# Image 0 normalised straight from PSUM into both partition halves, its tents stored by even and odd pieces

## The diff under test

For image 0 alone: the statistics are taken from PSUM, the sums of the groups are computed for both halves of the partitions, and ScalarE and VectorE write the normalised rows from PSUM into both halves (the other images keep GpSimd's pass and the copy by DMA). Its tents are computed in two halves, `h`=0 for the even pieces and `h`=1 for the odd ones. The first two pieces' tents are written by the sync queue, each with a semaphore of its own that the load of the piece waits for; those of pieces 2 to 7 and the offsets are written by ScalarE's queue. The copies of image 1 to the upper partitions and to DRAM are issued behind the load of piece 1. The order on TensorE, VectorE and ScalarE ahead of the first turn changes as shown.

```diff
         return self.rows(b).rearrange("c (q h r) w -> c q h (r w)", h=2, r=BR)[:, :, h, :]
+    def upper_rows(self, b, h):
+
+        rows = self.img[C:P, b % 2, HALO - 1:HALO - 1 + H, :]
+        return rows.rearrange("c (q h r) w -> c q h (r w)", h=2, r=BR)[:, :, h, :]
+
     def load(self, sync, b):
         sync.dma_start(self.tok[:, b, :, :], self.x_blk[b]).then_inc(self.s_x[min(b, 2)], 16)
     def second_half(self, sync, b):
         sync.wait_ge(self.s["pn"], b + 1)
-        sync.dma_start(self.img[C:P, b % 2, HALO - 1:HALO - 1 + H, :], self.rows(b)).then_inc(self.s_up[b % 2], 16)
+        if b == 0:
+            sync.wait_ge(self.s["raw_lo"], 1)
+        else:
+            sync.dma_start(self.img[C:P, b % 2, HALO - 1:HALO - 1 + H, :], self.rows(b)).then_inc(self.s_up[b % 2], 16)
         sync.dma_start(self.images[b].rearrange("c (h w) -> c h w", w=W), self.rows(b)).then_inc(self.s_img[b % 2], 16)
     def keep_tents(self, sync, b):
...
             sync.dma_start(place[:, :, PW:], self.tents[32 * j:32 * j + K * K, :, PW:]).then_inc(self.s_near, 16)
             sync.dma_start(place[:, :, 0:PW], self.tents[32 * j + K * K:32 * j + OCH, :, 0:PW]).then_inc(self.s_near, 16)
+    def first_tents(self, eng, h):
+
+        eng.wait_ge(self.s["t_ok"] if h else self.s_half, 1)
+        for rows, columns in ((slice(0, K * K), slice(PW, KINDS * PW)), (slice(K * K, OCH), slice(0, PW))):
+            eng.dma_start(self.near[0, h, :, columns], self.tents[rows, h, columns]).then_inc(self.s_first[h], 16)
+
+    def other_tents(self, eng):
+        eng.wait_ge(self.s["t_ok"], 1)
+        for j in range(1, 4):
+            place = self.near[0, 2 * j:2 * j + 2].rearrange("h a n -> a h n")
+            eng.dma_start(place[:, :, PW:], self.tents[32 * j:32 * j + K * K, :, PW:]).then_inc(self.s_near, 16)
+            eng.dma_start(place[:, :, 0:PW], self.tents[32 * j + K * K:32 * j + OCH, :, 0:PW]).then_inc(self.s_near, 16)
+
     def tents_kept(self, eng, b):
-        eng.wait_ge(self.s_near, 16 * 8 * (b + 1))
+        eng.wait_ge(self.s_near, 16 * (8 * b + 6))
+        if b == 0:
+            for h in range(2):
+                eng.wait_ge(self.s_first[h], 32)
     def to_channels(self, pe, b):
...
             eng.tensor_copy(self.half_rows(b, h), src).then_inc(self.s["raw_hi"], 1)
     def statistics(self, dve, b):
-        dve.wait_ge(self.s["raw_lo"], b + 1)
-        dve.wait_ge(self.s["raw_hi"], b + 1)
-        for n in range(2):
+        if b == 0:
+            dve.wait_ge(self.s["x_t"], 1)
+            for h in range(2):
+                dve.bn_stats(self.st[:, h, :], self.psum[C * h:C * h + C, 0, :]).then_inc(self.s["st"], 1)
+        else:
+            dve.wait_ge(self.s["raw_lo"], b + 1)
+            dve.wait_ge(self.s["raw_hi"], b + 1)
+        for n in range(2 if b > 0 else 0):
             dve.bn_stats(self.st[:, n, :], self.rows(b)[:, 16 * n:16 * n + 16, :].rearrange("c h w -> c (h w)")
                          ).then_inc(self.s["st"], 1)
         dve.wait_ge(self.s["st"], 2 * b + 2)
...
         dve.bn_aggr(self.mv[:, :], self.st[:, :, :]).then_inc(self.s["mv"], 1)
     def group_place(self, b):
-        return self.psum[0:C, self.bank(b) + (1 if b == 1 else 0), 0:3]
+        return self.psum[0:C, self.bank(b) + (1 if b < 2 else 0), 0:3]
     def group_sums(self, pe, b):
         grp = self.group_place(b)
         pe.wait_ge(self.s["mv"], b + 1)
+        if b == 0:
+            top = self.psum[C:P, 1, 0:3]
+            pe.matmul(top[:, 0:2], self.cst("same")[0:C, 0:C], self.mv[:, :], start=True, stop=True)
+            pe.matmul(top[:, 2:3], self.cst("diff")[0:C, 0:C], self.mv[:, 0:1], start=True, stop=True)
         pe.matmul(grp[:, 0:2], self.cst("same")[0:C, 0:C], self.mv[:, :], start=True, stop=True)
         pe.matmul(grp[:, 2:3], self.cst("diff")[0:C, 0:C], self.mv[:, 0:1], start=True, stop=True).then_inc(self.s["grp"], 1)
     def scales(self, dve, b):
-        gs = self.gs
+        gs = self.gs if b == 0 else self.gs[0:C]
         dve.wait_ge(self.s["grp"], b + 1)
         if b > 0:
             dve.wait_ge(self.s["pn"], b)
-        dve.tensor_copy(gs[:, 0:3], self.group_place(b)).then_inc(self.s["gcp"], 1)
+        if b == 1:
+            dve.wait_ge(self.s["raw_lo"], 1)
+        dve.tensor_copy(gs[:, 0:3], self.psum[:, 1, 0:3] if b == 0 else self.group_place(b)).then_inc(self.s["gcp"], 1)
         dve.wait_ge(self.s["gcp"], b + 1)
         dve.scalar_tensor_tensor(gs[:, 3:4], gs[:, 2:3], gs[:, 2:3], gs[:, 1:2],
                                  ALU.mult, ALU.add).then_inc(self.s["vv"], 1)
     def normalise(self, pool, b):
-        gs = self.gs
+        gs = self.gs if b == 0 else self.gs[0:C]
         pool.wait_ge(self.s["vv"], b + 1)
         pool.sem_inc(self.s_past, 1)
         pool.tensor_scalar(gs[:, 3:4], gs[:, 3:4], GN_EPS, None, ALU.add).then_inc(self.s["rs1"], 1)
         pool.wait_ge(self.s["rs1"], b + 1)
-        pool.tensor_tensor(gs[:, 4:5], gs[:, 3:4], self.cst("half")[0:C, 0:1], ALU.pow).then_inc(self.s["rstd"], 1)
+        pool.tensor_tensor(gs[:, 4:5], gs[:, 3:4], self.cst("half")[0:P if b == 0 else C, 0:1], ALU.pow).then_inc(self.s["rstd"], 1)
+        if b == 0:
+            return
         pool.wait_ge(self.s["rstd"], b + 1)
         pool.tensor_scalar(self.rows(b), self.rows(b), gs[:, 0:1], gs[:, 4:5], ALU.subtract, ALU.mult).then_inc(self.s["pn"], 1)
+
+    def shift_out(self, dve):
+        gs = self.gs
+        dve.wait_ge(self.s["rstd"], 1)
+        dve.scalar_tensor_tensor(gs[:, 5:6], gs[:, 0:1], -1.0, gs[:, 4:5], ALU.mult, ALU.mult).then_inc(self.s["nmr"], 1)
+
+    def normalise_odd(self, dve):
+
+        gs, src = self.gs, self.psum[C:P, 0, :].rearrange("c (q n) -> c q n", n=P)
+        dve.tensor_scalar(self.half_rows(0, 1), src, gs[C:P, 0:1], gs[C:P, 4:5], ALU.subtract, ALU.mult
+                          ).then_inc(self.s["raw_hi"], 1)
+        dve.tensor_scalar(self.upper_rows(0, 1), src, gs[C:P, 0:1], gs[C:P, 4:5], ALU.subtract, ALU.mult
+                          ).then_inc(self.s["pn"], 1)
+
+    def normalise_even(self, act):
+
+        gs, src = self.gs, self.psum[0:C, 0, :].rearrange("c (q n) -> c q n", n=P)
+        act.wait_ge(self.s["pad0"], 1)
+        act.wait_ge(self.s["nmr"], 1)
+        act.activation(self.upper_rows(0, 0), src, ACT.Identity, bias=gs[0:C, 5:6], scale=gs[0:C, 4:5])
+        act.activation(self.half_rows(0, 0), src, ACT.Identity, bias=gs[0:C, 5:6], scale=gs[0:C, 4:5]
+                       ).then_inc(self.s["raw_lo"], 1)
     def offsets(self, pe, b):
         img, ow_pair, ow_last = self.img, self.ow_pair, self.ow_last
         u, offP = b % 2, self.psum[:, 0, 0:2 * P]
         pe.wait_ge(self.s["pn"], b + 1)
-        pe.wait_ge(self.s_up[u], 16 * (b // 2 + 1))
+        if b == 0:
+            pe.wait_ge(self.s["raw_lo"], 1)
+        else:
+            pe.wait_ge(self.s_up[u], 16 * (b // 2 + u))
         for n, kx in enumerate((1, 0, 2)):
             a, z = max(0, 1 - kx), min(W, W + 1 - kx)
             for j in range(4):
...
         act.activation(self.offT[:, :, :], self.psum[:, 0, 0:2 * P].rearrange("p (h q) -> p h q", h=2), ACT.Identity,
                        bias=self.ob[:, 0:1]).then_inc(self.s["off_sb"], 1)
+    def first_distances(self, dve):
+        kinds = self.cst("kinds").rearrange("p (k n) -> p k n", k=KINDS)
+        dve.wait_ge(self.s["off_sb"], 1)
+        for h in range(2):
+            dve.tensor_tensor(self.tents[:, h, :].rearrange("p (k n) -> p k n", k=KINDS),
+                              self.offT[:, h, :].unsqueeze(1).to_broadcast([P, KINDS, PW]), kinds,
+                              ALU.add).then_inc(self.s["t_raw"] if h else self.s_dist, 1)
+        dve.tensor_reduce(self.mx[:, 0:1], self.offT[:, :, :], AX.XY, ALU.max,
+                          apply_absolute_value=True).then_inc(self.s["mx"], 1)
+
     def distances(self, dve, b):
         kinds = self.cst("kinds").rearrange("p (k n) -> p k n", k=KINDS)
         if b > 0:
...
             act.wait_ge(self.s["t_abs"], b + 1)
             act.activation(now, now, ACT.Relu, bias=1.0, scale=-1.0).then_inc(self.s["t_ok"], 1)
+
+    def first_tent(self, act, h):
+        now = self.tents[:, h, PW:]
+        act.wait_ge(self.s["t_raw"] if h else self.s_dist, 1)
+        act.activation(now, now, ACT.Abs).then_inc(self.s["t_abs"] if h else self.s_near_abs, 1)
+        act.wait_ge(self.s["t_abs"] if h else self.s_near_abs, 1)
+        act.activation(now, now, ACT.Relu, bias=1.0, scale=-1.0).then_inc(self.s["t_ok"] if h else self.s_half, 1)
     def largest_of_all(self, dve):
         dve.wait_ge(self.s["mx"], B)
...
         def load_piece(sync, q):
             b, p = divmod(q, PIECES)
-            if p == 0:
+            if b == 0 and p < 2:
+                sync.wait_ge(prep.s_first[p], 32)
+            elif p == 0 or q == 2:
                 prep.tents_kept(sync, b)
             if q >= STG:
                 sync.wait_ge(f["w_ok"], K * (q - STG + 1))
...
```

(44 more changed lines are left out.)

## The computation

```python
# x: (8, 32, 32, 64) float32; 8 images, 64 channels
x = x + deform_conv(group_norm(x))      # 3x3 deformable convolution, offsets by a plain 3x3 convolution
t = x.reshape(8, 1024, 64)
t = t + causal_attention(layer_norm(t)) # one head of 64
t = t + expert_ffn(layer_norm(t))       # 32 experts, each takes its 8 best tokens
# in deform_conv, of the normalised image:
offsets = conv3x3(xn, offset_w) + offset_b          # 2 x 9 values per pixel
val = bilinear(xn, y + ky + dy, x + kx + dx)        # zero outside of the image
out = einsum("bhwkc,kcf->bhwf", val, kernel) + bias
```

## Baseline

| | |
|---|---|
| median of 3 runs | 514.88 us (513.55 to 520.61) |
| profiled execution | 514.03 us, its span 512.1 us |
| TensorE matmuls busy | 426.3 us (83%) |
| VectorE busy | 314.8 us (61%) |
| ScalarE busy | 277.6 us (54%) |
| GpSimd busy | 150.5 us (29%) |
| HBM | 141 GB/s over the span |
| granted TensorE clock | 0.953 |

### One profiled run, no edit

The page is one execution under the profiler, slowest core; times in us unless marked ns, Lnnn a source line. Parts: engine busy times, 40 slices in busy tenths (PEclk is TensorE's granted clock), DMA queues, the critical chain, the costliest instruction groups (busy, mean ns, idle before and its releaser), DMA issues.

```text
span 512.1 us, 13478 instructions
## 1 busy us (share of the span) xinstructions
PE 426.3 (83%) x5733; PEld 295.7 (58%) x5733; DVE 314.8 (61%) x450; ACT 277.6 (54%) x462; POOL 150.5 (29%) x105
## 2 busy tenths in 40 slices
PE   2521984989999999999999999999998995892691
PEld 1210662756776676667667776766676664460561
DVE  3215554855878688768867885877597646424422
ACT  1032454266756766686667567756765652451411
POOL 3600002510464074409423840654033202301000
PEclk9999998689999999999999999999999999796797
DMA  9749979778696779568776959595877076000008
GB/s 238 139 97 219 220 145 210 184 157 186 152 206 132 169 160 232 125 144 198 175 160 140 221 121 208 140 219 111 188 163 158 3 156 202 2 1 4 4 3 165
DMA packets 31826, 75.02 MB, mean 146 GB/s; under 512 B 21453, under 2 KB 23309, under 8 KB 25421
## 3 DMA queue, kind: packets, MB, share of 16 engines
q1 hardware_dynamic: 26942, 72.06, 62.9%
q10 hardware_dynamic: 4816, 2.01, 1.6%
HBM read 64.95 MB, written 7.01 MB: 141 GB/s over the span
## 4 chain that ended last, share of the span: by engine, by line
PE 72%; DMA 9%; DVE 5%; ACT 5%; POOL 2%; issue 2%; SPq 2%; ACTq 0%; POOLq 0%; DVEq 0%
PE psum L989 19%; PE psum L869 9%; PE psum L956 8%; PE psum L884 8%; PE psum L896 7%; DMA stage<-near 7%; PE psum L999 3%; PE psum L260 2%; PE psum L267 2%; PE psum L904 2%; PE psum L938 2%; PE psum L945 2%; DVE wring L785 1%; PE psum L918 1%; SPq L601 1%
## 5 line engine op out<-in xcount | busy, mean ns | idle before, releaser
L785 DVE TENSOR_TENSOR wring<-stage 96x640 f32<-96x640 f32 x192 | 162.4, 890 | 37.8 <-ACT stage L634 28.9
L989 PE MATMUL psum<-wring,zring 96*64 96x160 f32 (+4 forms) x1728 | 130.7, 294 | 1.5 <-DVE wring L785 1.1
L989 PEld LDWEIGHTS psum<-wring,zring 96*64 96x64 f32 x1728 | 106.3, 141 | 26.3 <-issue 22.5
L749 DVE TENSOR_REDUCE negmax<-psum 128x1 f32<-128x256 f32 (+3 forms) x64 | 52.5, 821 | 47.5 <-PE psum L869 46.8
L956 PE MATMUL psum<-kern,img 64*32 64x192 f32 x1536 | 60.1, 350 | 24.7 <-ACT wA L1443 17.1
L641 ACT ACTIVATE zring<-psum 96x768 f32<-96x768 f32 x64 | 51.3, 802 | 29.7 <-PE psum L956 29.7
L679 ACT ACTIVATE prob<-psum,negmax 128x256 f32<-128x256 f32 (+3 forms) x64 | 50.4, 789 | 25.1 <-DVE negmax L749 24.2
L660 ACT ACTIVATE pT<-psum 128x512 f32<-128x512 f32 (+2 forms) x96 | 46.1, 485 | 30.9 <-PE psum L884 30.8
L956 PEld LDWEIGHTS psum<-kern,img 64*32 64x32 f32 x1536 | 30.2, 111 | 45.7 <-ACT wA L1443 17.4
L869 PE MATMUL psum<-keys,asked 64*128 64x128 f32 (+3 forms) x240 | 52.9, 483 | 3.9 <-DVE asked L745 3.9
L245 POOL TENSOR_SCALAR gs<-gs 64x1 f32<-64x1 f32 x8 | 2.3, 286 | 175.2 <-DVE gs L237 175.2
(11 more groups left out here) (137 smaller groups left out, 475.4 us busy)
## 6 DMA issues: line engine op xcount, KB each, us to landing
stage<-near SPq DMA_DIRECT2D x192, 288.0 KB, 5.6
wring<-in_w SPq DMA_DIRECT2D x1, 2080.0 KB
tok<-in_x SPq DMA_DIRECT2D x8, 256.0 KB, 5.7
img<-img SPq DMA_DIRECT2D x8, 256.0 KB, 3.2
images<-img SPq DMA_DIRECT2D x8, 256.0 KB, 3.8
stage<-in_w SPq DMA_DIRECT2D x1, 2048.0 KB
near<-tents SPq DMA_DIRECT2D x32, 45.0 KB
shifts<-offT SPq DMA_DIRECT2D x8, 128.0 KB, 6.7
```

The lines of the kernel that those rows point to most:

```text
L749: dve.tensor_reduce(negmax[:, t:t + 1], wide(t, a), AX.XY, ALU.max, negate=True).then_inc(s["mx"], 1)
L785: dve.tensor_tensor(rows[:, ky, :, place], stage[0:KX, q % STG, ky, 1:, :], stage[0:KX, q % STG, ky, 0, :].unsqueeze(1).to_broadcast([KX, ...
L989: ins = pe.matmul(psum[C * e:C * e + C, 2 + half, (lo % 16) * W:(lo % 16 + n) * W], zring[0:KX, q % ZRING, i % 2 * 2 + e, ky * C:(ky + 1) ...
```

## Forecast, written ahead of the run

The start was taken as bound by image 0's dependent chain, then by weight transfers: piece 0 about 10 us sooner, about 4 us given back, the rest some 6 to 7 us sooner; 508.2 us, range 503.8 to 512.5.

## On the chip

The kernel now needs 1.9% less time.

The changed kernel takes 506.20 us (median of 10 runs, 504.95 to 518.55) against 516.79 us for the kernel before, in executions on the same chip (median of 10). The ratio is 0.9807, 95% interval 0.9755 to 0.9859: about 1.9% faster. Two further comparisons of the same two kernels gave 506.61 against 515.25 us, ratio 0.9825 (0.9771 to 0.9879), and 514.14 against 515.51 us, ratio 0.9916 (0.9858 to 0.9974).

What follows compares the result with a forecast made beforehand.

Steps and rivals of the forecast that it cites:

- The step up to the offsets: Image 0's chain, statistics and normalising from PSUM: offsets start 5.5 to 6.7 us sooner.
- the late weights: Weights TensorE waits for before the offsets: if they land only near 13.6 us, the lower figure, 5.5 us, holds.
- The step from the offsets to the first load: Half the distances and tent passes, two writes instead of eight, ahead of the first load: about 4.2 us saved.
- What the transfers give back: Moved copies, tents and offsets share the DMA engines with the first turn's pieces: about 4 us lost at 215 GB/s.
- That the start's gain moves the end with it: TensorE is full only from about 105 us on, so the end moves too, except where transfers take it back.
- The way to a slower time: Ahead of the second turn: image 1's rows and tents late, TensorE longer at its lower clock, about 518 us.

## Review

### Why the prediction was right

The forecast was 508.2 us, about 6.7 us less than before; the changed kernel took 506.2 us, a ratio of 0.9807 (0.9755 to 0.9859), so some 10 us less. The main cause is the one forecast: the chain of dependent steps ahead of the first load of weights is 9.66 us shorter (the load is issued at 24.17 instead of 33.83 us), and in the executions compared nearly all of it reaches the end: the span is 503.4 instead of 512.1 us, and both took about 53 us from the last attention's result to the end. What was mis-sized is the part given back. That the median fell inside the forecast range is in part luck: in a third comparison it was 514.1 us against 515.5 (ratio 0.9916, 0.9858 to 0.9974), above the range's upper end of 512.5, as seven of its ten executions took 512 to 520 us.

- *The step up to the offsets, forecast 5.5 to 6.7 us.* Measured 5.41 (offsets start at 13.53 instead of 18.94 us), just below the lower end, but for another reason than the late weights that the forecast named, which had landed by 11 us. TensorE waited for ScalarE's second pass, whose end was at 13.4 us; VectorE's two passes were done at about 12.2. ScalarE's load of its table, 1.28 us, which the forecast took out of the chain, did not go: it had stood ahead of the raw copy and moved ahead of the first normalising pass, where it is on the chain again. The passes took 0.77 to 0.82 us, not 0.6 to 0.7. The Trainium skill, "ScalarE: Activation LUTs", section "What ACT_TABLE_LOAD costs", gives about 1283 ns for the load whatever the set; the trace agrees with 1.28 us.
- *The step from the offsets to the first load, forecast 4.2 us.* Measured 4.25 (9.35 becomes 5.10). With the tents made whole again the first load came 4.27 us later, and the ratio to the kernel before was 0.9903 (0.9860 to 0.9945), where the changed kernel had 0.9825 in the same comparison. So about half of the gain is that of normalising from PSUM together with the new order on the engines, which was not tried alone, and half that of the split. The split alone, in the kernel before, brought the first load 4.08 us forward; its time, ratio 0.9954 (0.9907 to 1.0000), did not settle how much of that lasted.
- *What the transfers give back, forecast about 4 us.* The writes moved beside the transfers of the pieces (an image's weights come in eight of them) were to cost their bytes at 215 GB/s. This is the term that was wrong. Piece 7 was still 8.50 us sooner, so 0.9 us of piece 0's 9.36 had been given back, and at the last attention the distance was 8.9 us. The moved transfers are 0.82 MB by the trace, not 0.9. With 0.38 MB of them, all writes to DRAM, left out, pieces 0 and 7 came within 0.24 us of where they had been: these writes cost the pieces nothing. The forecast took 98% busy at 215 GB/s for a full set of DMA engines; with the writes beside the pieces they moved 235 GB/s. What shows is a gap of 5.2 to 5.7 us instead of 4.0 between pieces 1 and 2, in the kernels that issue the second image's copy to the upper partitions there, and about half of it was made up before piece 7. That it is this copy was not shown by moving it alone.
- *That the start's gain moves the end with it.* Held, where TensorE's clock ahead of the second turn was alike: the first half of image 1's convolution leaves PSUM at 113.5 instead of 122.7 us, and from there to the last attention all ten profiled executions, of all the kernels, take 336.3 to 337.2 us.
- *The way to a slower time: the gap ahead of the second turn grows, as image 1's rows and tents come late, and TensorE works longer at its lower clock.* Its cause did not come about: image 1's tents are written from 58.4 us on instead of 67.25. Its effect did in part. In another execution of the changed kernel, of 507.67 us, whose first load was even 10.4 us sooner, TensorE had a granted clock of 0.73 instead of 0.81 from piece 7 to image 1's convolution, was busy 47.8 instead of 44.4 us with the same matmuls, and that convolution left PSUM at 116.3 us: 6.4 us sooner than before, not 9.2. Why the clock came back later there is open.
- *A rival that was not in the prediction: the scaled product wA, for which TensorE waits ahead of its first turn, taken out of PSUM before instead of behind the first column tents.* TensorE starts its turn much sooner with it, and with the line put back the median rose to 513.5 us. But a second time the kernels with and without it took 514.0 and 514.1 us, and that line alone, in the kernel before, gave a ratio of 0.9996 (0.9972 to 1.0019). Nothing shows it to be part of the cause. Why eight of its twelve executions took over 513 us the first time is open.

### What to carry to other kernels

Where a pipeline is full from an early point on, microseconds taken from the dependent chain that fills it can come out at the end nearly one for one, however little the busy shares change: here 9.66 us at the first load were 9.2 at the second image's convolution, but 10.4 us were only 6.4 in an execution where TensorE's clock came back later. A busy share of 98% of the DMA engines doesn't show that other transfers will push them back: leave the bytes out once and see whether anything moves, as nothing did here with 0.38 MB. When an operation is taken off ScalarE's start, look where the table load in front of it goes; here it moved to the activation that then came first, onto the chain again.

### What the runs showed of the hardware

The last part of the kernel, from the last attention's result to the end, took 53.0 to 53.3 us in six of the ten profiled executions and 59.9 to 60.8 us in the other four, with the same instructions. TensorE's rows there, of an execution of the changed kernel (53.3 us) and behind it of the changed kernel with the scaled product wA put back behind the first column tents (60.8 us; timeline of TensorE, the expert's first layer):

```profile
475.96 1.93 PE L1414 MATMUL psum<-wring,tents 65*32 65x256 f32 x32 [0.60 <-DVE tents L1329]
```

```profile
474.52 3.64 PE L1414 MATMUL psum<-wring,tents 65*32 65x256 f32 x32 [0.60 <-DVE tents L1329]
```

The same 32 matmuls take 1.93 us in one and 3.64 us in the other. The granted clock of these stretches (busy time by stretch; the clock stands behind the five engines), again of the changed kernel and then of the other:

```profile
452.00:472.00 20.00, 7.97 (x86) 5.28 (x87) 10.00 (x17) 4.58 (x9) 1.64 (x1) 0.58 0.02 4
472.00:492.00 20.00, 18.19 (x409) 12.53 (x408) 5.50 (x11) 5.59 (x9) 0.00 (x0) 0.99 0.01 4
```

```profile
452.00:472.00 20.00, 9.77 (x120) 6.72 (x124) 8.27 (x14) 5.18 (x10) 1.64 (x1) 0.50 0.02 4
472.00:492.00 20.00, 19.07 (x261) 10.45 (x254) 3.40 (x7) 3.89 (x6) 0.00 (x0) 0.60 0.01 3
```

In the first stretch TensorE was busy for only 8 and 10 us of 20, and the granted clock was 0.58 and 0.50, that is near or at 1.2 GHz, half of the full 2.4 GHz. In the one it was back at 2.4 GHz for nearly all of the next 20 us (0.99), in the other only late (0.60), behind much the same work. The Trainium skill, "TensorE: Matmul & The Clock Gate", section "What's actually happening", says that the rise comes at a different point from run to run, which the trace bears out, and that it costs under 1% of a typical kernel; here the two executions differ by 60.8 - 53.3 = 7.5 us, 1.5% of 503 us, nearly as large as what the change was worth, so here the measurement decides. What made the clock come back late is not shown. Medians of a few executions are then not enough to judge a single line of a change: putting that line back read as 6.9 us once and as nothing the second time.

A second thing: the kernel before shows nine tenths or more of the clock in all its slices up to 77 us, and yet TensorE is not fast in all of them. There 24 matmuls of one form took 1.52 us and later 0.87 us (timeline of TensorE, kernel before):

```profile
54.01 1.52 PE L956 MATMUL psum<-kern,img 64*32 64x192 f32 x24
...
61.80 0.87 PE L956 MATMUL psum<-kern,img 64*32 64x192 f32 x24 [0.59 <-ACT offT L280]
```

The durations tell the level there, the clock's column does not. In the changed kernel's execution of 507.67 us the two agree: the same 24 matmuls took 1.52 us in a stretch with a granted clock of 0.50 (at 41.5 us) and 0.87 us in one with 1.00 (at 55.1 us).
